# Moving the one-position-per-row shift of the relative-position tables from the reads of a scratch buffer to its writes

## The chip, the cores and the metric

One core of a Trainium2 chip runs the whole program. The metric is the device time of one execution, in microseconds (us), as the median over several executions. A profiled execution gives the trace from which all rows below come.

## The reference, cut to what matters

The program is one transformer layer over 16 sequences of 512 positions with 256 features: a modulated layer norm, attention with relative positions (16 heads of 16 features), and a mixture of experts. Only the attention scores matter here:

```
rel_pos = clip(k - q + 128, 0, 255)          # 512 x 512
p2c_pos = clip(q - k + 128, 0, 255)
scores  = Q K^T * scale
c2p     = take_along_axis(Q pos_key^T,   rel_pos)      # one 512 x 256 table per head
p2c     = take_along_axis(K pos_query^T, p2c_pos)^T
probs   = softmax(scores + c2p * scale + p2c * scale)
```

Each head needs two 512 x 256 tables. In row q of the first table the entry that belongs to key k sits at column k - q + 128: from row to row the needed stretch moves on by one position.

## The kernel before, in words

The program has stages one after the other: setup, projections (`build_qkv`), attention (`build_attention`), normalisation and routing (`build_post`), experts (`build_sparse`), and a last sum (`build_final`). The change is in attention alone, which takes the stretch from about 400 to 2570 us of the span.

Attention walks over 16 sequences and, within each, over 8 pairs of heads, 128 pairs in all. `T` is 512, `S` is 256 (columns of a table), `P` is 128, `TT` is 4 blocks of 128 rows, and a pair's two heads lie interleaved, so that every position is 2 values of 4 bytes. For each pair:

- TensorE multiplies the tables out (L919); VectorE copies the first to `genC` (L872), ScalarE the second to `genP` (L833); GpSimd adds a correction to the clipped ends (L812, L818).
- `write` (L716) stores each table from 128 partitions to a scratch buffer in memory, `scrC` or `scrP`: 128 partitions x 4 blocks, so 512 rows of `2*S` values, 2048 bytes each. A row has a place of `2*PITCH` = 768 values, 3072 bytes. What lies between two rows is zero and stays so.
- `shear` reads the tables back along a diagonal: the step from one row to the next in the reads is `2*(PITCH - 1)` values, 3064 bytes, so each row is read from one position (8 bytes) earlier against its own start. Per table it issues 2 reads of 64 partitions with 2 rows of 2560 bytes each (L730: 128 rows per read) and 4 edge pieces of 64 partitions, two with rows of 1536 bytes and two with rows of 2048 (L741). They land in `CS` and `PS`.
- TensorE forms the scores of 8 tiles (two heads, four row blocks each) in a bank: products (L932, L934), then `PS` transposed and added (L938). VectorE adds `CS` and takes the row's extreme (L882); ScalarE exponentiates (L839); TensorE transposes the probabilities (L947), ScalarE copies them back (L847), and TensorE multiplies them with the values (L980).

One transfer of a later stage serves as a comparison: `build_sparse` loads an expert's weights (`sx_raw<-in_wexp`, L1752) into 128 partitions in rows of 3080 bytes that lie end to end in memory, so that they start at every multiple of 8 bytes.

All transfers of attention are issued by SyncE in a fixed order. In the round of pair p it waits until pair p-1 is scored, loads two heads of the stacked projections for later (`at_st`, L699: 52 partitions, 2 rows of 2048 bytes each), waits for `scrC` of pair p+1 to be written, issues the 6 pieces of its `CS`, then the 6 of its `PS`, and then the two writes of pair p+2. All buffers are doubled. In two of the 8 rounds of a sequence it also stores the context (`ctxd`) and loads values (`at_val`).

Of the kernel before, what the change touches and what calls it, by code (L numbers as in the profile page):

```python
# [28 lines left out]
P = 128  # L29
B, T, D = 16, 512, 256  # L30
DC = D // P
TT = T // P
# [5 lines left out]
S = 2 * SPAN  # L38
PITCH = S + SPAN
WIN = PITCH  # L40
EDGE = WIN - P
HALF = WIN - 64
# [17 lines left out]
def at(n):  # L60

    return n + CREDIT


def dma_at(n):

    return 16 * (n + CREDIT)


def credit(eng, sems, dma_sems):
    for s in sems:
        eng.sem_inc(s, CREDIT)  # L74
    for s in dma_sems:
        eng.sem_inc(s, 16 * CREDIT)  # L76
# [519 lines left out]
def build_attention(nc, d):  # L596
# [7 lines left out]
    with ExitStack() as ctx:  # L604
# [35 lines left out]
        written = [[sem(f"at_written{k}{i}") for i in range(NB)] for k in "CP"]  # L640
        sheared = [[sem(f"at_sheared{k}{i}") for i in range(NB)] for k in "CP"]
# [12 lines left out]
        def turns(eng):  # L654

            return nc.Fori(0, TURNS, engines=[eng.engine], hint_back_edge=True)

        def rows_of(n, count=64):

            return (n // 2) % (SLOTS // 2), slice(64 * (n % 2), 64 * (n % 2) + count)  # L660

        def head_use(it, n):

            return it * (H // SLOTS) + n // SLOTS

        def use(it, p):

            return it * (PAIRS // NB) + p // NB
# [16 lines left out]
        @block.sync  # L685
        def _(sp):
            credit(sp, [c_made, p_made, c_out, p_out, fixed, tri_made, scored, biased, exped, turned,
                        copied, summed, paired],
                   head_in + val_in + written[0] + written[1] + sheared[0] + sheared[1] + ctx_out)
            for s in d["early_sems"]:  # L690
                sp.sem_clear(s)
            sp.dma_start(ident[:, :], d["ident"]).then_inc(consts, 16)
            sp.dma_start(tri[:, :, :], d["tri"]).then_inc(consts, 16)
            sp.dma_start(tab[:, :, :, :].bitcast(F32), d["tabs"].rearrange("g p k s -> p g k s")).then_inc(consts, 16)
            sp.wait_ge(cleared, 1)

            def load_head(it, n):
                u, rows = rows_of(n, ROWS)
                sp.dma_start(st[u][rows, :, :].bitcast(F32),  # L699
                             d["stack"][bass.ds((it + n // H) % B, 1)].squeeze(0)[:, :, n % H].rearrange("z r t -> r z t"))\  # L700
                    .then_inc(head_in[n % SLOTS], 16)

            def load_vals(b, u):

                sp.dma_start(val[u][:, :, :, :].rearrange("p g t e -> p g (t e)"),
                             d["vals"][bass.ds(b, 1)].squeeze(0)[:, u * PAIRS // 2:(u + 1) * PAIRS // 2])\
                    .then_inc(val_in[u], 16)

            def write(it, p):

                i = p % NB
                size = 2 * TT * P * PITCH
                for k, (t, src) in enumerate((("scrC", genC), ("scrP", genP))):
                    sp.wait_ge(fixed, at(it * 2 * PAIRS + 2 * p + k + 1))
                    sp.wait_ge(sheared[k][i], dma_at(PIECES * use(it, p)))
                    sp.dma_start(d[t][i, 2 * P:2 * P + size].rearrange("(t p n) -> p t n", p=P, n=2 * PITCH)  # L716
                                 [:, :, 0:2 * S], src[i][:, :, :]).then_inc(written[k][i], 16)

            def shear(it, p):
                i = p % NB  # L720
                size = 2 * TT * P * PITCH
                sp.wait_ge(biased, at(it * TILES + PAIR * (p - NB + 1)))
                for k, (t, dst) in enumerate((("scrC", CS), ("scrP", PS))):
                    sp.wait_ge(written[k][i], dma_at(use(it, p) + 1))
                    a = d[t][i, 2 * (P - k):2 * (P - k) + size]

                    for half in range(2):
                        r = 64 * half
                        b = dst[i][r:r + 64, :, :]
                        sp.dma_start(bass.AP(b.tensor, b.offset + 2 * (T + r),  # L730
                                             [list(b.ap[0]), [2 * (T + P), 2], [1, 2 * HALF]]),
                                     bass.AP(a.tensor, a.offset + 2 * (P * PITCH + r * PITCH),
                                             [[2 * (PITCH - 1), 64], [2 * P * PITCH, 2], [1, 2 * HALF]]))\
                            .then_inc(sheared[k][i], 16)

                    for blk, r, c0, n in ((0, 0, 0, EDGE - 64), (0, 64, 0, EDGE), (TT - 1, 0, 0, EDGE),
                                          (TT - 1, 64, 64, EDGE - 64)):
                        first = blk * P - P if blk else 0
                        skip = 0 if blk else P
                        b = dst[i][r:r + 64, :, :]  # L740
                        sp.dma_start(bass.AP(b.tensor, b.offset + 2 * (blk * T + first + c0),  # L741
                                             [list(b.ap[0]), [1, 2 * n]]),
                                     bass.AP(a.tensor, a.offset + 2 * (blk * P * PITCH + r * (PITCH - 1) + skip + c0),
                                             [[2 * (PITCH - 1), 64], [1, 2 * n]])).then_inc(sheared[k][i], 16)

            def store(b, u):
                sp.dma_start(d["ctxd"][bass.ds(b, 1)].squeeze(0)[u], cx[u][:, :, :]).then_inc(ctx_out[u], 16)

            for n in range(LOAD):
                load_head(0, n)  # L750
            load_vals(0, 0)
            sp.wait_ge(zeroed, 1)
            for p in range(WRITE):
                write(0, p)
            shear(0, 0)
            with turns(sp) as it:
                for p in range(PAIRS):

                    sp.wait_ge(scored, at(it * TILES + PAIR * p))
                    for n in range(2 * p + LOAD, 2 * p + LOAD + 2):  # L760
                        load_head(it, n)
                    shear(it, p + 1)
                    write(it, p + WRITE)
                    if p == 2:


                        sp.wait_ge(paired, at(it * PAIRS))
                        store((it + TURNS - 1) % TURNS, 1)
                        load_vals(it, 1)
                    if p == 6:  # L770
                        sp.wait_ge(paired, at(it * PAIRS + PAIRS // 2))
                        store(it, 0)
                        load_vals((it + 1) % TURNS, 0)
            sp.wait_ge(scored, at(TURNS * TILES))
            for n in range(LOAD, SLOTS):
                load_head(TURNS, n)
            shear(TURNS, 1)
            sp.wait_ge(paired, at(TURNS * PAIRS))
            store(TURNS - 1, 1)
            for n in range(SLOTS):  # L780
                sp.wait_ge(head_in[n], dma_at(head_use(TURNS, n) + 1))
            for n in range(NB):
                for k in range(2):
                    sp.wait_ge(sheared[k][n], dma_at(PIECES * (use(TURNS, n) + 1)))
                    sp.wait_ge(written[k][n], dma_at(use(TURNS, n) + (n < WRITE)))
            for u in range(2):
                sp.wait_ge(val_in[u], dma_at(TURNS + 1 - u))
                sp.wait_ge(ctx_out[u], dma_at(STORES * (TURNS + u)))
# [1433 lines left out]
```

## Time and profile before

| | |
|---|---|
| median of 3 runs | 4578.24 us (4576.18 to 4606.35) |
| profiled execution, its own time | 4590.32 us |
| its span, first to last instruction | 4588.5 us |
| mean granted TensorE clock over the span | 0.873 of full speed |
| busy share of the span | PE 78%, PEld 58%, DVE 59%, ACT 54%, POOL 50% |
| hardware queue q1 (SyncE's transfers) | 500782 packets, 1070.21 MB, 75.8% of 16 engines' span |

The busy shares are means over stages with different limits, so they say little of attention alone. The profiled execution is 12 us slower than the median. A share of the 16 DMA engines can pass 100%, since a packet's record may begin before the one ahead of it has ended.

### The profile page before, as it was taken

What the parts mean: (1) busy time and instruction counts of PE and PEld (TensorE: products, weight loads), DVE (VectorE), ACT (ScalarE), POOL (GpSimd) and SP (SyncE); (2) the same over time, 40 slices, a digit from 0 to 9 for tenths busy, and PEclk for the clock granted to TensorE, in tenths of its full rate; (3) what the DMA queues carried; (4) which work ended last, traced back from release to release, by engine and by line L of the source; (5) the groups of instructions that cost most, each with busy time, mean ns of one, the idle gap of its engine ahead of it and who ended that gap; (6) DMA issues with size and microseconds to landing.
All of it is one profiled execution on the core that took longest, in us unless ns stands there. A gap on an engine that the chain in (4) does not pass through costs nothing. (4 is left out here: it accounts for less than half of the span.)

```text
span 4588.5 us, 84666 instructions
## 1 busy us (share of the span) xinstructions
PE 3600.3 (78%) x22270; PEld 2673.5 (58%) x22270; DVE 2685.5 (59%) x6305; ACT 2472.4 (54%) x4412; POOL 2274.3 (50%) x1778
## 2 busy tenths in 40 slices
PE   6683999999999999999999557566629999899700
PEld 4562666666666666666666456555527878788600
DVE  3662555555555555555555366565528888788687
ACT  0341777777777777676777322221127777777500
POOL 0003343443343333444433167777737777677666
PEclk7896999999999999999999776666669999999855
DMA  3698999999999999999999534444488888788799
GB/s 144 200 314 262 292 304 308 305 301 306 310 299 308 299 297 300 302 299 300 303 303 294 167 141 171 160 170 166 185 305 274 276 279 274 262 273 280 244 414 407
DMA packets 556297, 1238.72 MB, mean 270 GB/s; under 512 B 72812, under 2 KB 158605, under 8 KB 546398
## 3 DMA queue, kind: packets, MB, share of 16 engines
q1 hardware_dynamic: 500782, 1070.21, 75.8%
q0 software_dynamic: 55296, 167.85, 9.2%
q10 hardware_dynamic: 176, 0.20, 0.0%
q8 instruction: 14, 0.23, 0.0%
q14 instruction: 29, 0.24, 0.0%
HBM read 667.74 MB, written 570.24 MB: 270 GB/s over the span
## 5 line engine op out<-in xcount | busy, mean ns | idle before, releaser
L882 DVE CUSTOM_DVE_ANT_0 at_scores<-at_bS,at_CS 128x512 f32<-128x512 f32 x1034 | 727.3, 703 | 986.9 <-PE at_bS L938 976.8
L839 ACT ACTIVATE at_probs<-at_scores,at_negmax 128x512 f32<-128x512 f32 x1034 | 747.3, 723 | 597.7 <-DVE at_negmax L882 579.8
L1782 POOL DMA_INDIRECT yk<-sx_y,sx_ids x640 | 671.5, 1049 | 307.9 <-issue 214.9
L812 POOL TENSOR_TENSOR at_tri_val<-at_tri,at_genC 128x768 f32<-128x768 f32 x131 | 193.3, 1476 | 1264.0 <-DVE at_genC L872 1263.9
L947 PE MATMUL at_bT<-at_ident,at_probs 128*128 128x128 f32 x4128 | 630.8, 276 | 0.0
L1249 POOL DMA_INDIRECT rows<-po_hrow,po_idx x512 | 533.0, 1041 | 154.5 <-issue 149.9
L847 ACT ACTIVATE at_probsT<-at_bT 128x512 f32<-128x512 f32 x1032 | 602.3, 584 | 0.0
L938 PE MATMUL at_bS<-at_ident,at_PS 128*128 128x128 f32 x2585 | 592.5, 328 | 0.0
L947 PEld LDWEIGHTS at_bT<-at_ident,at_probs 128*128 128x128 f32 x4128 | 504.9, 146 | 1.0 <-issue 0.6
L938 PEld LDWEIGHTS at_bS<-at_ident,at_PS 128*128 128x128 f32 x2585 | 390.2, 207 | 184.3 <-issue 116.1
L872 DVE COPY at_genC<-at_bC 128x512 f32<-128x512 f32 x528 | 362.5, 687 | 83.0 <-PE at_bC L919 81.2
L934 PE MATMUL at_bS<-at_st 48*128 48x512 f32 (+3 forms) x1034 | 362.0, 350 | 26.1 <-DMA at_PS<-scrP 25.0
L980 PE MATMUL at_bX<-at_probsT,at_val 128*32 128x256 f32 (+1 forms) x4096 | 325.0, 392 | 57.9 <-ACT at_probsT L847 57.9
L833 ACT ACTIVATE at_genP<-at_bP 128x512 f32<-128x512 f32 x528 | 306.5, 580 | 89.9 <-PE at_bP L919 84.2
L919 PE MATMUL at_bC<-at_tab,at_st 128*128 128x512 f32 x528 | 264.0, 500 | 85.8 <-DMA at_st<-stack 81.4
L932 PEld LDWEIGHTS at_bS<-at_st 64*128 64x128 f32 x775 | 144.1, 186 | 288.9 <-issue 191.6
L1949 PE MATMUL sx_px<-sx_ident,sx_xr 128*128 128x128 f32 x1296 | 186.1, 283 | 154.8 <-DMA sx_xr<-rows 127.0
L932 PE MATMUL at_bS<-at_st 64*128 64x128 f32 (+2 forms) x775 | 300.3, 387 | 0.0
L1863 DVE TENSOR_TENSOR sx_xlo<-sx_px,sx_xhi 128x512 fp32r<-128x512 f32 x324 | 207.8, 682 | 97.0 <-ACT sx_xhi L1809 93.3
L934 PEld LDWEIGHTS at_bS<-at_st 48*128 48x128 f32 x1034 | 195.9, 189 | 98.8 <-issue 52.3
L1949 PEld LDWEIGHTS sx_px<-sx_ident,sx_xr 128*128 128x128 f32 x1296 | 143.6, 143 | 182.7 <-issue 113.2
L1850 ACT ACTIVATE sx_y<-sx_py,sx_weight 128x256 f32<-128x256 f32 x640 | 248.3, 470 | 0.0
(281 smaller groups left out, 7255.7 us busy)
## 6 DMA issues: line engine op xcount, KB each, us to landing
scrC<-at_genC SPq DMA_DIRECT2D x130, 1024.0 KB, 7.9
scrP<-at_genP SPq DMA_DIRECT2D x130, 1024.0 KB, 10.0
sx_xr<-rows SPq DMA_DIRECT2D x164, 640.0 KB, 4.6
at_CS<-scrC SPq DMA_DIRECT2D x260, 320.0 KB, 5.7
at_PS<-scrP SPq DMA_DIRECT2D x260, 320.0 KB, 6.3
fi_yk<-yk SPq DMA_DIRECT2D x18, 4096.0 KB, 19.7
sx_raw<-in_wexp SPq DMA_DIRECT2D x164, 385.0 KB
at_st<-stack SPq DMA_DIRECT2D x264, 208.0 KB
```

The costliest lines, as they stand in the source:

```text
L839: nc.scalar.activation(probs[t % 2][:, :], scores[t % 2][:, :], ACT.Exp, bias=negmax[:, qb:qb + 1], scale=-1.0).then_inc(exped, 1)
L847: nc.scalar.activation(probsT[n % 4][:, :, qb * P:(qb + 1) * P], b_T[tr % 2][:, :] .rearrange("p (k q) -> p k q", q=P), ACT.Copy).then_inc ...
L872: nc.vector.tensor_copy(genC[p % NB][:, blk, :], b_C[:, :]).then_inc(c_out, 1)
L882: nc.vector.tensor_tensor_reduce(out=scores[t % 2][:, :], in0=b_S[t % 2][:, :], in1=of_head(CS[n // 2 % NB][:, qb, :], n % 2), scale=-SCAL ...
L932: nc.tensor.matmul(b_S[t % 2][:, 0:qb * P], st[u][left, 0, q], st[u][left, 1, 0:qb * P], start=True, stop=True, skip_group_check=True)
L934: nc.tensor.matmul(b_S[t % 2][:, qb * P:T], st[u][right, 0, q], st[u][right, 1, qb * P:T], start=qb == 0, stop=True, skip_group_check=True)
L938: mm = nc.tensor.matmul(b_S[t % 2][:, kb * P:(kb + 1) * P], of_head(PS[n // 2 % NB][:, kb, :], n % 2)[:, q], ident[:, :], start=False, sto ...
L947: mm = nc.tensor.transpose(b_T[tr % 2][:, kb * P:(kb + 1) * P], probs[tr % 2][:, kb * P:(kb + 1) * P], ident[:, :])
L980: mm = nc.tensor.matmul(b_X[pair % 2][r:r + rows, 0:2 * P], val[u][:, g, kb, DKS * h:DKS * h + rows], probsT[2 * (pair % 2) + h][:, kb, w ...
L1249: nc.gpsimd.indirect_dma_start(d["rows"], bass.IndirectOffsetOnAxis(ap=idx[u][:, t, k:k + 1], axis=0), hrow[u][:, t, :], None).then_inc(sc ...
L1782: nc.gpsimd.indirect_dma_start(d["yk"], bass.IndirectOffsetOnAxis(ap=ids[j][:, t:t + 1], axis=0), y[j][:, t, :], None).then_inc(added[j % ...
L1949: mm = nc.tensor.transpose(p_x[c][:, t * P:(t + 1) * P], xr[j][:, t, c * P:(c + 1) * P], ident[:, :])
```

## The change

The shift moves from the read to the write. A table's row is now stored with a step of `2*(PITCH + 1)` values, 3080 bytes, so each row starts one position further within its place of 3072 bytes; the reads step by `2*PITCH` values, 3072 bytes. For the second table (`k` = 1) the extra position moves from the read's base to the write's. Counted from the start of the buffer, the written rows started on multiples of 1024 bytes before and start at multiples of 8 bytes after; the read rows started at multiples of 8 bytes before and start on multiples of 512 bytes after. Each transfer keeps its place in the order, its rows' number and length, its partitions, its semaphores, and what it waits for.

```
             def write(it, p):
...
-                    sp.dma_start(d[t][i, 2 * P:2 * P + size].rearrange("(t p n) -> p t n", p=P, n=2 * PITCH)
-                                 [:, :, 0:2 * S], src[i][:, :, :]).then_inc(written[k][i], 16)
+                    a = d[t][i, 2 * (P + k):2 * (P + k) + size]
+                    sp.dma_start(bass.AP(a.tensor, a.offset, [[2 * (PITCH + 1), P], [2 * P * PITCH, TT], [1, 2 * S]]),
+                                 src[i][:, :, :]).then_inc(written[k][i], 16)
...
             def shear(it, p):
...
-                    a = d[t][i, 2 * (P - k):2 * (P - k) + size]
+                    a = d[t][i, 2 * P:2 * P + size]
...
-                                     bass.AP(a.tensor, a.offset + 2 * (P * PITCH + r * PITCH),
-                                             [[2 * (PITCH - 1), 64], [2 * P * PITCH, 2], [1, 2 * HALF]]))\
+                                     bass.AP(a.tensor, a.offset + 2 * (P * PITCH + r * (PITCH + 1)),
+                                             [[2 * PITCH, 64], [2 * P * PITCH, 2], [1, 2 * HALF]]))\
...
-                                     bass.AP(a.tensor, a.offset + 2 * (blk * P * PITCH + r * (PITCH - 1) + skip + c0),
-                                             [[2 * (PITCH - 1), 64], [1, 2 * n]])).then_inc(sheared[k][i], 16)
+                                     bass.AP(a.tensor, a.offset + 2 * ((blk * P + r) * PITCH + skip + c0),
+                                             [[2 * PITCH, 64], [1, 2 * n]])).then_inc(sheared[k][i], 16)
```

## Rows read from the trace of the kernel before

**Rows 1.** Page, the span in 40 equal slices, tenths: engine, clock, transfers.

```profile
PE   6683999999999999999999557566629999899700
...
PEclk7896999999999999999999776666669999999855
DMA  3698999999999999999999534444488888788799
```

**Rows 2.** Stretch of attention: us, busy (x instructions), PEclk, DMA share, GB/s.

```profile
560.00:2560.00 2000.00, 1895.31 (x12935) 1237.92 (x12934) 1034.82 (x2563) 1420.64 (x2440) 799.68 (x488) 0.98 1.04 302
```

**Rows 3.** Waits of TensorE, 560 to 2560: in total, times, longest us.

```profile
PE at_bX L980 <- ACT at_probsT L847: 55.2, 122, 0.5
PE at_bC L919 <- DMA at_st<-stack: 37.3, 24, 2.6
PE at_bS L934 <- DMA at_PS<-scrP: 10.8, 31, 0.7
```

**Rows 4.** Single microseconds, columns of group 2; the middle one lowest of 34.

```profile
1507.00:1508.00 1.00, 1.00 (x7) 0.76 (x7) 0.68 (x3) 0.89 (x2) 0.24 (x1) 1.00 1.08 418
...
1510.00:1511.00 1.00, 1.00 (x8) 0.70 (x7) 0.83 (x3) 0.27 (x2) 1.00 (x1) 1.00 0.90 338
...
1513.00:1514.00 1.00, 1.00 (x7) 0.87 (x8) 0.00 (x0) 0.68 (x2) 1.00 (x1) 1.00 1.07 200
```

**Rows 5.** Transfers from 560 to 2560: queue, packets, MB, share of 16 engines.

```profile
q1 hardware_dynamic: 314667, 604.68, 103.8%
```

**Rows 6.** Page, transfers issued: count, KB each, us from issue to landing.

```profile
scrC<-at_genC SPq DMA_DIRECT2D x130, 1024.0 KB, 7.9
...
at_CS<-scrC SPq DMA_DIRECT2D x260, 320.0 KB, 5.7
...
at_st<-stack SPq DMA_DIRECT2D x264, 208.0 KB
```

**Rows 7.** SyncE's issues in one round: start us, us, line, transfer.

```profile
1501.62 0.40 SPq L716 DMA_DIRECT2D scrC<-at_genC  x1
1502.19 0.40 SPq L716 DMA_DIRECT2D scrP<-at_genP  x1
...
1509.35 1.34 SPq L730 DMA_DIRECT2D at_CS<-scrC  x2
...
1514.59 2.52 SPq L741 DMA_DIRECT2D at_PS<-scrP  x4
1517.28 0.47 SPq L716 DMA_DIRECT2D scrC<-at_genC  x1
```

**Rows 8.** SyncE's own waits, 560 to 2560: in total, times, longest us.

```profile
SPq L699 <- PE at_bS L938: 498.0, 121, 9.8
SPq L730 <- DMA scrC<-at_genC: 112.8, 60, 2.9
```

**Rows 9.** Transfers of 427 to 429, first write of a table alone.

```profile
q1 hardware_dynamic: 373, 0.76, 102.0%
```

**Rows 10.** Transfers of 414.5 to 418, first loads of at_st, 2048-byte rows.

```profile
DMA packets 406, 0.74 MB, mean 212 GB/s; under 512 B 44, under 2 KB 44, under 8 KB 406
...
q1 hardware_dynamic: 406, 0.74, 86.6%
```

**Rows 11.** Transfers of 441 to 442.5, first diagonal reads of CS.

```profile
DMA packets 155, 0.33 MB, mean 218 GB/s; under 512 B 17, under 2 KB 42, under 8 KB 155
...
q1 hardware_dynamic: 155, 0.33, 105.1%
```

**Rows 12.** Transfers of 3414 to 3415.2, sx_raw<-in_wexp, rows of 3080 bytes.

```profile
DMA packets 82, 0.20 MB, mean 164 GB/s; under 512 B 18, under 2 KB 18, under 8 KB 82
...
q1 hardware_dynamic: 82, 0.20, 41.5%
```

**Rows 13.** Transfers of 2592.3 to 2594, small loads of the next stage.

```profile
q1 hardware_dynamic: 687, 0.04, 25.3%
```

**Rows 14.** A stretch without a clock dip, columns of group 2.

```profile
790.00:900.00 110.00, 105.18 (x734) 68.75 (x733) 58.02 (x144) 80.69 (x140) 45.90 (x28) 1.00 1.04 308
```

## The prediction

> **What bounds the kernel now.** I read the page's 40 slices first, to find the stage; then the attention stretch as one window; then what TensorE waits for there; then the transfers. In the slices attention is the long plateau in which PE and DMA both show 9, from about slice 4 to slice 22 [rows 1]. In the 2000 us from 560 to 2560 TensorE is busy 1895 us, and the 16 DMA engines show a share of 104% [rows 2]. VectorE, ScalarE and GpSimd have slack there and are left out.
>
> So two things run at their limit. On TensorE's side the waits are small: 55.2 us for the copied probabilities, once in each of 122 rounds, and 48.1 us for transfers (37.3 on the loaded heads, 10.8 on `PS`) [rows 3]. A round takes 2000 / 122 = 16.4 us. If no transfer were ever late, TensorE would save 48.1 / 122 = 0.39 us of it. On the transfers' side the reader should see that there is no idle time at all: of 34 single microseconds, a little over two rounds, the lowest share is 0.90 and the others are at 1.0 or above [rows 4]. The engines always have a backlog, although SyncE itself waits 498 us for TensorE [rows 8]: the writes that it queued last are still moving while it waits, and the next reads are queued before they are done [rows 7]. The bytes per microsecond tell two kinds of work apart: 418 GB/s while tables are written, 200 GB/s while they are read along the diagonal, at the same share [rows 4]. From this I conclude that time added to the transfers lengthens the round nearly one for one, while time taken from them pays only until TensorE is the bound, 0.4 us further on or somewhat more with the clock.
>
> **The sum of a round.** All packets of a round take 1.038 x 16 x 16.4 = 272 engine-us [rows 2, 5]. Its 1024 written rows (two tables of 512) take 1.020 x 32 us / 373 = 87.5 ns each when nothing else moves [rows 9], so 89.6 engine-us or a third of all. The diagonal reads are 512 rows of 2560 bytes, 256 of 1536 and 256 of 2048, 2.23 MB. In a stretch of almost nothing else, 138 such packets and 17 small ones took 1.051 x 24 = 25.2 engine-us for 0.33 MB, 13 bytes per ns on an engine [rows 11], so 171 engine-us for the round. The written rows move at 23 bytes per ns. The change touches both terms and nothing else of the round.
>
> **Part 1: the reads become aligned.** If the 8-byte steps are what makes them slow, they would rise to the speed of the writes, and 171 would become about 97 engine-us. Two rows speak against it. The first loads of `at_st` are reads whose rows start on whole multiples of 2048 bytes, and still they move at 212 GB/s in total, where the diagonal reads move at 218 [rows 10, 11]. And the expert weights are read in rows of 3080 bytes that start at every multiple of 8 bytes, and 64 of those and 18 small packets take 0.415 x 19.2 = 7.97 engine-us, 122 ns or 25 bytes per ns for each [rows 12]: better than an aligned write. What the slow reads share is that each lands in at most 64 partitions, while the fast transfers have 128 partitions on their side of SBUF. The change leaves that as it is. The bounds of this part are a gain of 0 and a gain of 74 engine-us; I take 0, the value of both nearest rows. A loss I exclude, because the new step of 3072 bytes in memory is the step at which the writes run at full speed today.
>
> The Trainium skill (SBUF — State Buffer, Door 1: The DMA port swizzle) says the same of partitions: up to 64 of them, starting at 0 or at 64, reach 8 of 16 ports, at most about 218 GB/s. The trace agrees, with 212 and 218. By that rule part 1 gains nothing; by a rule of alignment it would gain what the faster rival below does.
>
> **Part 2: the writes become unaligned.** No transfer of this trace writes long rows to memory from an odd address, so the price is bounded. From below: a row of 2048 bytes at the best rate in the trace, 25 bytes per ns, takes 82 ns, 5.5 ns less than now; this would be 5.5 x 1024 / 16 = 0.35 us a round, so 45 us over 130 writes of a pair. Nothing in a worse address explains a gain, though, so I count this end only as the coarseness of the rows. From above: the rows move as slowly as the diagonal reads, 2048 / 13 = 157 ns, which adds 70 x 1024 / 16 = 4.5 us of transfers to a round; divided by the 1.038 by which records overlap, 4.3 us, and 560 us over 130. I take 87.5 ns as now, by the nearest row with the same kind of address, the expert weights: there the cut at both ends of a row costs nothing that can be seen [rows 12]. That row is a read, and this is the weak step.
>
> **Part 3: everything else.** SyncE issues the same 12 pieces and 2 writes in a round, with the same dimensions (1.34 us for two, 2.52 us for four, 0.40 us for one [rows 7]); only steps and offsets differ, so no issue time is added, no wait is added or moved, and what queues behind each wait is what queued there before. The chain from a written table to its reads (7.9 us to landing, then 5.7 [rows 6]) keeps its length as long as the rows keep their price. `written` is waited for 60 times at L730, 112.8 us in all [rows 8]; a later landing would show here first.
>
> **Sum.** 0 + 0 + 0. The profiled execution took 4590.32 us (span 4588.5), 12 us above the median of the runs shown. I set the forecast against the median: 4580 us.
>
> **Rival 1, slower: the cut ends of written rows cost.** A row that starts and ends inside a unit of memory may need an extra piece at each end. If each piece costs what the smallest packets cost, 0.253 x 27.2 us / 687 = 10 ns [rows 13], a row goes from 87.5 to 107.5 ns, the round gains 20 x 64 / 1.038 = 1.23 us, and 130 of them 160 us: 4740. The decisive point is low: since the transfers have no slack, 6 ns a row (1024 x 6 / 16 / 1.038 = 0.37 us, 48 us in all) is already over 1%. It would show as `scrC` landing later and as SyncE waiting longer for `written`. For it speaks that so little is enough, and that no written row of this trace tests it; against it, the reads with the same cut ends [rows 12].
>
> The Trainium skill (Collectives: The Full Stack, Rules for kernel authors) wants buffers aligned to 32 bytes, since otherwise the hardware reads, modifies and writes. It says so of the buffers of collectives, and no row here shows it; the writes of this change would fall under it, and by it the time would be this rival's.
>
> **Rival 2, faster: the reads do gain from alignment.** Then transfers fall from 272 to about 198 engine-us a round, 12 us, and TensorE becomes the only bound. The gain is what transfers cost it: 48.1 us of waits [rows 3], and with them the clock, whose mean is 0.98 here [rows 2], so in some of the time it stands at the lower of its two levels, 1.2 instead of 2.4 GHz. The stretch from 790 to 900, which has no dip, holds 6.67 matmuls per us [rows 14], the whole 6.47 [rows 2]; at the higher rate the 12935 matmuls take 61 us less, 64 us over all 128 pairs: 4515. With waits and all of the clock's loss (2% of 2000 us) it could be 4490. Against it stand rows 10 and 12.
>
> **Rival 3: both at once, or the change does nothing to the addresses that count.** If reads gain and writes pay, the sum is near zero: at 157 ns the writes lose 70 x 1024 = 72 engine-us where the reads win 74. This lies within the forecast's 1% and is counted there.
>
> **How the numbers follow.** About 1%, 46 us, is what measurements of this kernel can tell from no change; its three runs span 30 us. The forecast (with rival 3) has 0.55, rival 1 has 0.32, rival 2 has 0.13. Below 4525 lie most of rival 2's cases; above 4790, where a row would cost over some 114 ns, a third of rival 1's. So the range from 4525 to 4790 leaves out about 2 in 10. Faster by over 1% (under 4532) is 0.13, slower by over 1% (over 4624) is 0.32.
>
> **What would show it.** Right: with the changed kernel, the first write alone still at about 87 ns a packet, the diagonal reads still at about 218 GB/s, the stage's share still at 104%, and `scrC` landing in about 8 us. Part 1 is wrong if single microseconds of the read phases pass 300 GB/s and the share falls under 0.9. Part 2 is wrong if the write alone takes over 93 ns a packet. The reasoning on the bound is wrong if transfers grow and the round does not.

## The result and the profile after

The changed kernel took 4691.9 us as the median of 4 runs (4687.11 to 4694.74), the kernel before in the same comparison 4578.12 us: a ratio of 1.0231, with a 95% interval of 1.0204 to 1.0258. That is 114 us slower. The profiled execution took 4687.11 us, its span is 4685.2 us, 96.7 us longer than that of before, whose profiled execution was 12 us above its median. Three of the executions behind the ratios below fell into a slower state (5132.95 and 4639.17 us of the kernel before, 7214.92 us of the changed kernel with reads of 128 partitions), and all ratios leave them out.

Behind the change a line number is one higher than before from L717 on. The page's slices show that the plateau of attention is longer and otherwise alike; this answers to [rows 1].

```profile
PE   6684999999999999999999666656529999999700
...
PEclk7896999999999999999999866666659999999955
DMA  3698999999999999999999834444478878888799
```

The same 2000 us of attention as in [rows 2], with the columns of that group:

```profile
560.00:2560.00 2000.00, 1854.77 (x12378) 1207.10 (x12379) 995.06 (x2453) 1363.44 (x2335) 763.59 (x467) 0.96 1.03 289
```

TensorE issues 12378 matmuls where it issued 12935, so a round takes 16.39 x 12935 / 12378 = 17.13 us, 0.74 us more; 128 rounds of that are 95 us, which is nearly all of the longer span. The transfers' share is 1.03, where it was 1.04. What TensorE waits for (in total, times, longest us), against [rows 3]:

```profile
PE at_bC L920 <- DMA at_st<-stack: 82.0, 47, 3.5
PE at_bX L981 <- ACT at_probsT L848: 52.5, 116, 0.5
PE at_bS L935 <- DMA at_PS<-scrP: 9.8, 26, 0.8
```

The wait for `at_st` has grown from 37.3 to 82.0 us, the others stand still. In a round of its own length that is 82.0 / 116.8 - 37.3 / 122 = 0.40 us. The mean granted clock fell from 0.98 to 0.96; two hundredths of 16.4 us are 0.33 us, about the rest. From 560 to 2360 the clock stands at the lower of its two levels (1.2 GHz) for 68 us in 11 stretches before and for 140 us in 23 stretches after, and each of these stretches begins shortly after TensorE has stood still for over 1 us. No wait other than that for `at_st` is so long, so this part of the loss comes with that wait too. The loads of `at_st` are queued behind the two writes of a pair, so what a write takes longer, these pay. Single microseconds, against [rows 4]; the first is one of the writes, the second the lowest share of 36, the third one in which TensorE stands still for `at_st` after a round with a store and a load of values:

```profile
1509.00:1510.00 1.00, 1.00 (x7) 0.75 (x7) 0.53 (x1) 1.00 (x2) 0.39 (x1) 1.00 1.05 375
...
1513.00:1514.00 1.00, 0.68 (x7) 0.45 (x5) 0.61 (x2) 0.98 (x2) 1.00 (x1) 1.00 0.91 276
...
1534.00:1535.00 1.00, 0.00 (x0) 0.00 (x0) 0.00 (x0) 0.55 (x1) 0.00 (x0) 1.00 1.07 241
```

Writes move at 375 GB/s instead of 418, and the engines are still never idle: the share in the third row is 1.07 while TensorE does nothing. Queue and issues, against [rows 5] and [rows 6] (packets, MB, share; count, KB each, us to landing):

```profile
q1 hardware_dynamic: 301062, 578.46, 103.4%
```

```profile
scrC<-at_genC SPq DMA_DIRECT2D x130, 1024.0 KB, 8.7
...
at_CS<-scrC SPq DMA_DIRECT2D x260, 320.0 KB, 5.4
```

An engine-us is one of the 16 DMA engines at work for one us. The engines work 1.034 x 32000 / 578.46 = 57.2 engine-us for a MB where they worked 1.038 x 32000 / 604.68 = 54.9, 4% more, which is the length of the round again. `scrC` lands after 8.7 instead of 7.9 us, the reads after 5.4 instead of 5.7.

The price of a row shows best in a stretch in which only writes move. Before, 3 us of one round; after, 3 us of another (the q1 line: packets, MB, share of 16 engines):

```profile
DMA packets 614, 1.22 MB, mean 406 GB/s; under 512 B 18, under 2 KB 22, under 8 KB 614
...
q1 hardware_dynamic: 614, 1.22, 104.7%
```

```profile
DMA packets 569, 1.13 MB, mean 376 GB/s; under 512 B 17, under 2 KB 21, under 8 KB 569
...
q1 hardware_dynamic: 569, 1.13, 105.8%
```

Without the small packets at 9 ns this is 1.047 x 48 us for 596 and 1.058 x 48 us for 552 packets: 84 and 92 ns. Over all half-microseconds from 560 to 2360 in which only such rows move, the packet records give 84.4 before and 94.2 after. The first diagonal reads of `CS`, against [rows 11]:

```profile
DMA packets 157, 0.33 MB, mean 219 GB/s; under 512 B 21, under 2 KB 40, under 8 KB 157
...
q1 hardware_dynamic: 157, 0.33, 104.9%
```

219 GB/s and 1.049 x 24 = 25.2 engine-us for 0.33 MB, as before: the reads gained nothing from their even addresses.

### The profile page after: what moved, and what is told of

The parts are those of the page before. It is cut to its first block and busy times, and to the rows that moved or that the text cites. A ratio compares the mean times of both kernels' runs of the same rounds, so it can differ in the third digit from the quotient of the medians.

```text
span 4685.2 us, 84666 instructions
## 1 busy us (share of the span) xinstructions
PE 3648.7 (78%) x22270; PEld 2695.1 (58%) x22270; DVE 2693.6 (57%) x6305; ACT 2476.6 (53%) x4412; POOL 2267.7 (48%) x1778
## 5 line engine op out<-in xcount | busy, mean ns | idle before, releaser
L948 PE MATMUL at_bT<-at_ident,at_probs 128*128 128x128 f32 x4128 | 640.7, 279 | 0.0
```

The source lines that it names most:

```text
L948: mm = nc.tensor.transpose(b_T[tr % 2][:, kb * P:(kb + 1) * P], probs[tr % 2][:, kb * P:(kb + 1) * P], ident[:, :])
```

## The experiments

All comparisons are with runs of the kernel before on the same chip, as a ratio with its 95% interval. Theory: a written row whose address lies off some boundary costs about 10 ns more; the address of a read costs nothing, since the reads are slow for the 64 partitions they go to; and the transfers have no slack to hide it. Rivals: it is the step of 3080 bytes, not the start of a row; the reads did gain and the writes lost more.

**No shift at all.** Aligned writes and aligned reads at once:

```
-                    a = d[t][i, 2 * (P - k):2 * (P - k) + size]
+                    a = d[t][i, 2 * P:2 * P + size]
...
-                                             [[2 * (PITCH - 1), 64], [2 * P * PITCH, 2], [1, 2 * HALF]]))\
+                                             [[2 * PITCH, 64], [2 * P * PITCH, 2], [1, 2 * HALF]]))\
...
-                                     bass.AP(a.tensor, a.offset + 2 * (blk * P * PITCH + r * (PITCH - 1) + skip + c0),
-                                             [[2 * (PITCH - 1), 64], [1, 2 * n]])).then_inc(sheared[k][i], 16)
+                                     bass.AP(a.tensor, a.offset + 2 * (blk * P * PITCH + r * PITCH + skip + c0),
+                                             [[2 * PITCH, 64], [1, 2 * n]])).then_inc(sheared[k][i], 16)
```

> The shift is left out altogether (the tables are not turned into diagonals, so the scores are others than the reference's): rows are written at a step of 3072 bytes, aligned as before, and read at a step of 3072 bytes, aligned as after. Theory, only the address of the written rows costs and that of the reads is free: no change against the kernel before, 4578 us within 0.5%, packets of 2560 bytes still at 177 ns on average in attention. Rival, the aligned reads did gain and the writes lost more than that: faster than before by 1 to 2%, 4490 to 4530 us, with packets of 2560 bytes well under 177 ns.

Measured 4582.99 us, 0.9994 (0.9977 to 1.0011). The packets of 2560 bytes took 176 ns on average in attention, 177 before and 177 after. The alignment of the reads is worth nothing; the second rival falls.

**The content moved on by 8, 32, 64, 128 and 256 bytes.** The kernel before, all rows 3072 bytes apart, with one edit, here for 8 bytes (the others have 8, 16, 32 and 64 in place of the added 2):

```
-                    sp.dma_start(d[t][i, 2 * P:2 * P + size].rearrange("(t p n) -> p t n", p=P, n=2 * PITCH)
+                    sp.dma_start(d[t][i, 2 * P + 2:2 * P + 2 + size].rearrange("(t p n) -> p t n", p=P, n=2 * PITCH)
...
-                    a = d[t][i, 2 * (P - k):2 * (P - k) + size]
+                    a = d[t][i, 2 * (P - k) + 2:2 * (P - k) + 2 + size]
```

> The kernel before (shift in the reads, rows written at a step of 3072 bytes), with the whole scratch content moved on by 8 bytes, so that every written row starts 8 bytes behind a multiple of 1024. Theory, a start off the boundary costs each written row some 10 ns: as slow as the changed kernel, 4660 to 4710 us, written rows at 93 to 95 ns in attention instead of 84. Rival, it is the step of 3080 bytes (rows at ever other distances from the boundaries of memory, banks or channels) that costs: no change against before, 4578 us within 0.5%.

> As the run moved on by 8 bytes, but by 32 bytes. If the unit of memory that must not be cut is 32 bytes: as before, 4578 us within 0.5%, written rows at 84 ns. If the unit is 64 bytes or more: as slow as with 8 bytes. Under the rival, that the step of 3080 bytes costs and not the start, no change either, as with 8 bytes.

> As the run moved on by 8 bytes, but by 64 bytes. If the unit is 32 or 64 bytes: as before, 4578 us within 0.5%. If rows are cut into longer pieces at the boundaries of those (256 or 512 bytes) and an extra piece is what costs: still slow, 4640 to 4710 us, though with no unit of 64 bytes written in part.

> The kernel before with the scratch content moved on by 128 bytes. Theory A, memory is written in pieces of 256 bytes that start at multiples of 256: a row of 2048 bytes is then 9 pieces instead of 8, as with 32 and 64 bytes; written rows at about 93 ns, 4630 to 4650 us. Theory B, pieces of 128 bytes: back at the kernel before, 84 ns and 4578 us within 0.5%.

> The same, moved on by 256 bytes. Theory A, pieces of 256 bytes: back at the kernel before, written rows at 84 ns, within 0.5% of its time. Theory C, pieces of 512 bytes (5 instead of 4): as slow as with 64 bytes, 4630 to 4660 us.

Measured: 8 bytes 4687.33 us, 1.0209 (1.0178 to 1.0239); 32 bytes 4643.02, 1.0127 (1.0098 to 1.0155); 64 bytes 4646.49, 1.0123 (1.0091 to 1.0156); 128 bytes 4655.57, 1.0147 (1.0097 to 1.0196); 256 bytes 4587.89, 1.0012 (0.9984 to 1.0040). So a fixed start of 8 bytes gives the changed kernel's loss with no step of 3080 bytes anywhere: the first rival falls as well. The boundary that counts is 256 bytes, not 128 and not 512. Below it there are two levels, 1.3% for starts of 32 bytes and more, and 2.1% for one of 8. For 32 bytes this was neither of the two outcomes expected, no loss or all of it; the run with 128 bytes came a little above the time that it was given. The stage of the runs with 8, with 64 and with 256 bytes, one fence each (560 to 2360; columns as in [rows 2]):

```profile
560.00:2360.00 1800.00, 1670.78 (x11125) 1088.30 (x11123) 893.43 (x2204) 1225.55 (x2100) 687.97 (x420) 0.95 1.04 289
```

```profile
560.00:2360.00 1800.00, 1675.53 (x11240) 1089.05 (x11238) 902.91 (x2227) 1236.43 (x2122) 694.26 (x424) 0.97 1.04 292
```

```profile
560.00:2360.00 1800.00, 1705.77 (x11648) 1114.20 (x11647) 931.39 (x2307) 1279.36 (x2198) 720.50 (x440) 0.98 1.04 303
```

In 1800 us TensorE issues 11125, 11240 and 11648 matmuls, and the clock stands at 0.95, 0.97 and 0.98.

**Shorter rows.** Starts and ends are put on or off the boundary one by one, with rows of 1984, 2040, 2040 and 2016 bytes. Here the first (moved on by 64 bytes, ending on a multiple of 256):

```
-                                 [:, :, 0:2 * S], src[i][:, :, :]).then_inc(written[k][i], 16)
+                                 [:, :, 0:2 * S - 16], src[i][:, :, 0:2 * S - 16]).then_inc(written[k][i], 16)
```

> As the run moved on by 64 bytes, but each written row ends 64 bytes earlier, so on a multiple of 256: 1984 bytes in 8 pieces, the first a short one (the last 8 positions of a table's row are left out, so the scores at the far end are others). Theory, the number of pieces of 256 bytes that a row touches is what costs: back at 82 to 85 ns a row and within 0.5% of the kernel before. Rival, a start off the boundary costs by itself: about 90 ns a row, slower by 0.8 to 1.3%.

> As the run moved on by 8 bytes, but with rows of 2040 bytes that end on a multiple of 256: 8 pieces, of which one has an end inside a 32-byte unit (the last position of a table's row is left out). Theory, the piece is gone and half of what the cut units cost remains: 84 to 86 ns a row, between 0 and 0.7% slower than the kernel before. Rival, a row with an odd address pays the whole of it: slower by 1.8 to 2.4%, as with 8 bytes and full rows.

> The kernel before, rows starting on their boundary but of 2040 bytes, so cut at the end alone (the last position is left out). Theory, as the run before: 8 pieces, one cut unit, between 0 and 0.7% slower than the kernel before, rows at 84 to 86 ns, and the packets of 4096 bytes that follow the writes above 160 ns if the cut units are what holds them up. Rival, only the start matters: no change within 0.3%, 4096 bytes at 160 ns.

> Rows start 8 bytes behind their boundary and are 2016 bytes long, so that they end at 2024: 8 pieces, and both ends lie inside a 32-byte unit (the last 4 positions of a table's row are left out). Theory 1, units written in part at both ends are what the move by 8 bytes cost beyond that by 64: slower by 0.4 to 1%, and packets of 4096 bytes that follow the writes well above 160 ns. Theory 2, the piece count alone decides, and the additional cost belongs to a ninth piece of only 8 bytes: within 0.3% of the kernel before, 4096 bytes at 160 ns.

The table puts all kinds of written rows side by side. A piece is a stretch of 256 bytes that starts at a multiple of 256. The ns are means of the packet records from 560 to 2360: of a written row, in half-microseconds in which only packets of its length move (for rows of 2048 bytes these can be loads as well), and of the 4096-byte packets, nearly all of them the stores of `ctxd` that follow the writes.

| row in memory, bytes from its boundary | pieces of 256 touched | ends off a multiple of 256 / of 32 | ns a written row | ns a packet of 4096 | ratio |
|---|---|---|---|---|---|
| 0 to 2048 (before) | 8 | 0 / 0 | 84.4 | 160 | 1 |
| 256 to 2304 | 8 | 0 / 0 | 84.3 | 160 | 1.0012 (0.9984 to 1.0040) |
| 64 to 2048 | 8 | 1 / 0 | 81.4 | 160 | 0.9983 (0.9966 to 1.0000) |
| 8 to 2048 | 8 | 1 / 1 | 84.2 | 160 | 0.9999 (0.9982 to 1.0016) |
| 0 to 2040 | 8 | 1 / 1 | 84.2 | 160 | 1.0007 (0.9987 to 1.0027) |
| 128 to 2176 | 9 | 2 / 0 | 92.4 | 164 | 1.0147 (1.0097 to 1.0196) |
| 64 to 2112 | 9 | 2 / 0 | 93.1 | 164 | 1.0123 (1.0091 to 1.0156) |
| 32 to 2080 | 9 | 2 / 0 | 92.9 | 165 | 1.0127 (1.0098 to 1.0155) |
| 8 to 2056 | 9 | 2 / 2 | 95.1 | 195 | 1.0209 (1.0178 to 1.0239) |
| 8 j to 8 j + 2048 (the change) | mostly 9 | mostly 2 / 2 | 94.2 | 193 | 1.0231 (1.0204 to 1.0258) |
| 8 to 2024 | 8 | 2 / 2 | 91.5 | 210 | 1.0236 (1.0204 to 1.0268) |

Rows with one end off the boundary are free, whichever end it is and however odd the address. Rows with both ends off cost 7 to 11 ns. A start off the boundary is not enough by itself, so the rivals that said so fall. In three of the four runs the loss was none, as a count of pieces says; the part of the price expected to remain for one cut end did not show, in the times (0.9999 and 1.0007) or in the 4096-byte packets (160 ns). The last run did not agree with that count: with 8 pieces and both ends inside a 32-byte unit it lost as much as the changed kernel, 1.0236, where the count of pieces said no loss and the theory of cut units 0.4 to 1%. Its rows are not slow one by one: half of them take 82 ns or less, and the mean comes from long ones among them, of which 1 in 100 takes 249 ns or more. The queue, the store of `ctxd` and the stage of this run (count, KB, us to landing; columns of [rows 2]):

```profile
q1 hardware_dynamic: 269830, 515.16, 102.5%
...
ctxd<-at_cx SPq DMA_DIRECT2D x27, 512.0 KB, 11.5
```

```profile
560.00:2360.00 1800.00, 1667.59 (x11098) 1085.60 (x11100) 891.18 (x2200) 1220.06 (x2094) 685.90 (x419) 0.95 1.02 286
```

The store lands after 10.6 us in the kernel before; with a start of 64 bytes it takes 11.6 us, so its landing does not tell the two prices apart, and the time of its packets does. With 9 pieces and no cut unit it is the other way round: half of the rows take 93 ns or more, and few are much longer (1 in 100 takes over some 103 ns). The start of 8 bytes with full rows shows both: half take 93 ns or more, and 1 in 100 over 170. The reading that fits is of two prices that do not add up, one on every row that touches a ninth piece and one, felt by the transfers behind as well, on rows cut inside a 32-byte unit at both ends. Two things about it are not shown. No run has rows of 8 pieces with both ends off 256 but on multiples of 32, so the first price may be one for both ends off and not for the ninth piece; only the two kinds of packet records speak against it. And no row starts at 16 bytes, so the unit may be 16 bytes as well as 32. Why a single cut end is free was not settled. That the cost of one hides under what a row takes anyway is a conjecture; no run tests it.

**Reads of 128 partitions.** The six pieces of 64 partitions become three of 128, in the kernel before and in the changed one (there with steps of `2 * PITCH`):

```
+                    b = dst[i][:, :, :]
+                    sp.dma_start(bass.AP(b.tensor, b.offset + 2 * T,
+                                         [list(b.ap[0]), [2 * (T + P), 2], [1, 2 * WIN]]),
+                                 bass.AP(a.tensor, a.offset + 2 * P * PITCH,
+                                         [[2 * (PITCH - 1), P], [2 * P * PITCH, 2], [1, 2 * WIN]]))\
+                        .then_inc(sheared[k][i], 16)
...
+                        sp.dma_start(bass.AP(b.tensor, b.offset + 2 * (blk * T + first),
+                                             [list(b.ap[0]), [1, 2 * EDGE]]),
+                                     bass.AP(a.tensor, a.offset + 2 * (blk * P * PITCH + skip),
+                                             [[2 * (PITCH - 1), P], [1, 2 * EDGE]])).then_inc(sheared[k][i], 16)
```

> The kernel before with the reads of a table in 3 pieces of 128 partitions instead of 6 of 64: one of 2 rows of 3072 bytes and two of a row of 2048, still along the diagonal with a step of 3064 bytes; 1280 KB a table instead of 1088, the additional columns being zeros that the destination holds anyway. Theory, the reads were slow because each went to 64 partitions: packets of 3072 bytes at about 121 ns and those of 2048 at 84, though their addresses are odd; a round's packets fall from 272 to about 206 engine-us, TensorE becomes the bound, 4490 to 4530 us. Rival, odd addresses make them slow: 3072 bytes at over 200 ns, no gain or a loss from the additional bytes, 4580 to 4800 us.

> The changed kernel (odd addresses in the writes, even ones in the reads) with the same reads of 128 partitions. Theory, the change only hurts because the transfers have no slack: with slack the 10 ns a row are hidden, so within 0.5% of the kernel before with such reads, 4490 to 4540 us. Rival, reads at even addresses are faster where 64 partitions do not hide it: packets of 3072 bytes clearly shorter than in the run with odd addresses, and faster than it.

Measured: in the kernel before 4486.23 us, 0.9779 (0.9753 to 0.9805); in the changed one 4481.81 us, 0.9774 (0.9739 to 0.9808). Both are faster than either kernel, and a little below the times expected, though they read 18% more. First diagonal reads of the former, at odd addresses, then of the latter, at even ones:

```profile
DMA packets 147, 0.40 MB, mean 403 GB/s; under 512 B 10, under 2 KB 10, under 8 KB 147
...
q1 hardware_dynamic: 147, 0.40, 101.3%
```

```profile
DMA packets 173, 0.49 MB, mean 412 GB/s; under 512 B 7, under 2 KB 7, under 8 KB 173
...
q1 hardware_dynamic: 173, 0.49, 102.5%
```

403 and 412 GB/s: the odd address costs a read next to nothing, and with 128 partitions it has almost twice the rate. The edit makes the long rows longer too, 3072 instead of 2560 bytes, but that is not what helps: the edge pieces have rows of 2048 bytes, and from 439 to 440 us of the former, where they move alone, still at odd addresses, they go as fast:

```profile
DMA packets 219, 0.41 MB, mean 411 GB/s; under 512 B 20, under 2 KB 20, under 8 KB 219
```

That is 84 ns a packet; loads of rows of the same length into 52 partitions moved at 212 GB/s and took about 0.866 x 56 us / 362 = 134 ns [rows 10]. The stage and TensorE's waits of the former, then the stage of the latter:

```profile
560.00:2360.00 1800.00, 1747.39 (x12214) 1148.08 (x12212) 972.88 (x2420) 1337.68 (x2305) 756.45 (x463) 1.00 0.97 342
```

```profile
PE at_bX L976 <- ACT at_probsT L843: 52.6, 116, 0.5
```

```profile
560.00:2360.00 1800.00, 1747.69 (x12216) 1148.52 (x12208) 972.88 (x2421) 1337.70 (x2305) 756.48 (x463) 1.00 0.99 342
```

TensorE waits for no transfer any more, its clock stands at 1.00, and it issues 12214 matmuls in 1800 us, against 12216 with the odd writes. Where packets of 2048 bytes move alone, most of them writes, they still took 91.9 ns on average instead of 86.2, but now there is slack, and it costs nothing. The engines' share does not show this slack, since it still stands at 0.97 and 0.99; the missing waits do. One expectation missed: in attention as a whole the packets of 3072 bytes take 152 ns on average in both kernels, not 121; they are at 121 where reads move alone. A round of 1800 x 106 / 12214 = 15.6 us (a round has 12935 / 122 = 106 matmuls) then holds 0.97 x 16 x 15.6 = 242 engine-us, not 206.

## Why the prediction was right or wrong, point by point

- **The forecast** of 4580 us, no change, was missed: 4691.9 us. The range from 4525 to 4790 held it, as it was drawn to take in most of rival 1, slower, the case that came, which had 0.32.
- **The step that failed is part 2, the price of a written row.** It was set at no change by the nearest row, a read of 3080-byte rows at every multiple of 8 bytes. That a read passes freely there says nothing on writes. Measured: 84.4 to 94.2 ns, 9.8 ns a row, which at 1024 rows is 0.63 us a round, 0.60 after the division by 1.038. The stores and loads behind the writes got slower too: 32 packets of 4096 bytes a round at 33 ns each are 0.07 us. Together that is 0.67 of the 0.74 us measured.
- **Rival 1's place was right, its size too large**: two extra pieces of 10 ns each, 1.23 us a round, 160 us. The runs say 9.8 ns for both ends together. Its point of decision, that 6 ns a row are already over 1%, was a little low: 8.7 ns made 1.2% with a start of 64 bytes, so 6 ns would be about 0.85%.
- **Part 1 was right**: reads did not gain (176 and 177 ns), and the reason given, 64 partitions, was shown by the run that reads into 128 at odd addresses. The Trainium skill (SBUF — State Buffer, Door 1: The DMA port swizzle) puts up to 64 partitions on 8 of 16 ports; the runs agree, with 218 GB/s for 64 and 403 for 128, both at odd addresses.
- **The bound was right**: time added to transfers lengthened the round nearly one for one, and in the kernel with slack the same odd writes were free. Where it arrives was not foreseen: I named the wait for `written`, which grew from 112.8 to 144.2 us at the first read of `CS`, but TensorE's loss is the wait for `at_st`, and the lower clock that follows on such waits gave the other half.

SyncE's own waits after, against [rows 8]:

```profile
SPq L699 <- PE at_bS L939: 505.3, 117, 10.1
SPq L731 <- DMA scrC<-at_genC: 144.2, 64, 3.9
```

- **A marker that failed**: the first write alone was to take over 93 ns a packet if part 2 was wrong. It does not show it. The second write of the changed kernel, the first of `scrP`, moves alone as well; against [rows 9]:

```profile
q1 hardware_dynamic: 374, 0.75, 100.7%
```

1.007 x 32 us for 367 rows and 7 small packets are 88 ns, as before; the first write, from 427.6 to 429.6, gives 87. But the landings of the first three writes, in the quiet beginning, grow from 4.2, 4.1 and 4.1 us before to 4.3, 4.5 and 4.6 after. The third, the second write of `scrC`, has these rows (before, then after; count, KB, us to landing):

```profile
scrC<-at_genC SPq DMA_DIRECT2D x1, 1024.0 KB, 4.1
```

```profile
scrC<-at_genC SPq DMA_DIRECT2D x1, 1024.0 KB, 4.6
```

So at first the time is spent where the packets' records do not show it. That they show it only once writes press on each other fits the 94.2 ns later on, but no run separates it.

- **Rivals 2 and 3** fell with the run without shift, since no gain of the reads was there to be had or to be offset; but the sum of rival 2 came near, if too low: with the transfers out of the way the kernel takes 4486 us, 101 less than before on that chip, where 63 to 88 less (4515 to 4490) was worked out from the waits of TensorE and its clock.

## What to carry to other kernels

Before you move an odd address from the reads to the writes of a transfer, look what makes the reads slow: here it was the 64 partitions, and three reads of 128 gave 2.2% where the move lost 2.3%. In a kernel bound by its transfers, rows of about 2 KB that are written to memory should have at least one end on a multiple of 256 bytes; reads did not care. And when transfers are queued without a gap, ask which load stands behind the slower one: it was that load, not the slowed transfer's own reader, for which TensorE waited.

## What the runs showed of the hardware that was not expected

A row of 2048 bytes written to memory takes 84 ns when it touches 8 pieces of 256 bytes and 93 ns when it touches 9 (starts of 32, 64 and 128 bytes, where both ends are off a multiple of 256 as well), a ratio of 1.10 where the pieces have 1.125. The Trainium skill (DMA: Bandwidth & Descriptors, How a descriptor splits into AXI transactions) tells that a transfer is split at multiples of 256 bytes, and that one that starts off such a multiple fetches from the boundary below; the writes here agree with its boundary, while the reads show no price (403 GB/s at odd addresses).

A row whose two ends both lie inside a 32-byte unit (or one of 16, which no run tells from it) loses as much with 8 pieces (1.0236) as the changed kernel does with 9 (1.0231), and slows the 4096-byte packets behind it from 160 to 210 ns; a row cut at one end costs nothing (0.9999 and 1.0007). The Trainium skill (Collectives: The Full Stack, Rules for kernel authors) asks for 32 bytes of alignment of the buffers of collectives to keep the hardware from reading and modifying before it writes; the difference between a start of 8 and one of 32 bytes, 1.0209 against 1.0127, agrees with that, the free single end does not.
